# Chunk 0's Gram matrices and pairs moved from the start of the recurrence into the first stage

### What does this kernel compute?

```python
q = silu(_dconv_causal(x @ Wq, cqw, cqb))
k = silu(_dconv_causal(x @ Wk, ckw, ckb))
v = silu(_dconv_causal(x @ Wv, cvw, cvb))
...
a = jax.nn.sigmoid(x @ Wa + ba).reshape(b, s, NH, DV)
beta = jax.nn.sigmoid(x @ Wb + bb)
...
def step(St, inp):
    q_t, k_t, v_t, a_t, b_t = inp
    err = jnp.einsum('bhvk,bhk->bhv', St, k_t) - v_t
    St = a_t[..., None] * St - (b_t[..., None] * err)[..., None] * k_t[:, :, None, :]
    o_t = jnp.einsum('bhvk,bhk->bhv', St, q_t)
    return (St, o_t)
```

### Which lines change?

The order of the weights becomes A, V, K, Q, G. Behind the second G product of each head TensorE makes the four 32 by 32 Gram matrices of chunk 0 of that head; ScalarE copies them out and they are stored. In the last head k and the Gram matrices are stored ahead of A, and the compaction of chunk 0 is issued between the stores of r and vt. The recurrence starts with the loads of pairs, gates, v, and keys, in that order; its state products and starting values for chunk 0 (products with a state of zeros) are replaced by memsets on VectorE. The decays are staged in `kq[1]` instead of `Gm`.

```diff
-        A, V, Q, K, G = range(5)
-        YB = {V: 0, Q: 1, K: 0}
-        CV = {V: 0, Q: 1, K: 2}
+        A, V, K, Q, G = range(5)
+        YB = {V: 0, K: 1, Q: 0}
+        CV = {V: 0, K: 1, Q: 2}
...
                 sp.wait_ge(s_ng, h + 1)
                 store("ng")
+                def store_gram():
+                    sp.wait_ge(s_gk, h + 1)
+                    sp.dma_start(scr["gram"][0, 0:CH * HB * CH].rearrange("(j h x) -> h j x", j=CH, h=NH)[h, :, :], gk[:, :]).then_inc(s_st["gram"], 16)
+
+                if left == 0:
+                    sp.wait_ge(s_silu, 3 * h + 2)
+                    store("k")
+                    store_gram()
                 sp.wait_ge(s_pr, N_PR * (h + 1))
                 store("A")
...
+                if left == 0:
+                    sp.wait_ge(s_st["gram"], 16 * NH)
+                    with nc.allow_non_contiguous_dma(reason="compaction to the pairs, chunk 0"):
+                        compact_pairs(sp, scr, 0, s_st["gram"])
                 sp.wait_ge(s_vt, h + 1)
                 store("vt")
-                sp.wait_ge(s_silu, 3 * h + 2)
-                store("q")
+                if left:
+                    sp.wait_ge(s_silu, 3 * h + 2)
+                    store("k")
                 if left >= 2:
                     weights(h + 2)
                 sp.wait_ge(s_g, 4 * h + 8)
                 store("g")
+                if left:
+                    store_gram()
                 sp.wait_ge(s_silu, 3 * h + 3)
-                store("k")
+                store("q")
...
                 for b in range(B):
+                    if b == 2:
+                        act.wait_ge(s_gr, h + 1)
+                        if not first:
+                            act.wait_ge(s_st["gram"], 16 * h)
+                        nc.scalar.activation(gk[:, :], gram[0:CH, 0:B * CH], ACT.Copy).then_inc(s_gk, 1)
                     act.wait_ge(s_mm, TILES * h + PER_MAT * G + b + 1)
...
+            def grams(h, first):
+
+                pe.wait_ge(s_silu, 3 * h + 2)
+                if not first:
+                    pe.wait_ge(s_gk, h)
+                for b in range(B):
+                    k = outs["k"][:, 0, b, :]
+                    last = nc.tensor.matmul(gram[0:CH, CH * b:CH * (b + 1)], k, k, start=True, stop=True)
+                last.then_inc(s_gr, 1)
...
                         product(bank[j][:, :], mat, b).then_inc(s_mm, 1)
+                        if mat == G and b == 1:
+                            grams(h, first)
...
                 taps_of(V)
+                taps_of(K)
+                scaled_v(h)
                 taps_of(Q)
-                scaled_v(h)
-                taps_of(K)
                 split(G)
...
+def compact_pairs(sp, scr, c, sem):
+
+    row = HB * CH
+    off = [sum(BL - 1 - i for i in range(j)) for j in range(BL)]
+    for j in range(BL - 1):
+        first = j * row + j + 1
+        src = scr["gram"][c, first:first + NBL * (BL * row + BL)].rearrange("(n s) -> n s", n=NBL)[:, 0:row]
+        sp.dma_start(scr["pairs"][c, :, :, off[j]:off[j + 1]],
+                     src.rearrange("n (h t) -> n h t", t=CH)[:, :, 0:BL - 1 - j]).then_inc(sem, 16)
...
-        all_decays = Gm[:, :, :, :, :].rearrange("p g a i t -> p (g a i t)").rearrange("p (c x) -> p c x", c=NCH)
+        all_decays = kq[1][:, :, :, :].rearrange("p a h t -> p (a h t)").rearrange("p (c x) -> p c x", c=NCH)
...
+            load_gb(0, 0)
+            load(ng[:, :, :], "ng", 0, s_ngl)
+            load(vt[:, :, :], "vt", 0, s_vl)
             load_kq(0, 0)
             load_rr(0, 0)
+            load_gb(0, 1)
             sp.dma_start(all_decays, scr["r"][1, :, :, :, :, :].rearrange("c p h b n -> p c (h b n)")).then_inc(s_cr, 16)
-            for j in range(4):
-                write_gram(0, j, j)
-            load(vt[:, :, :], "vt", 0, s_vl)
-            compact(0)
-            load(ng[:, :, :], "ng", 0, s_ngl)
-            sp.wait_ge(s_gc, 16 * (BL - 1))
-            for n in range(NBL):
-                load_gb(0, n)
+            load_gb(0, 2)
+            load_gb(0, 3)
             sp.wait_ge(s_te, 8 + 4)
             sp.dma_start(scr["crow"].rearrange("c h v -> h c v"), decay_rows).then_inc(s_cr, 16)
             load_kq(1, 1)
...
-            for hf in range(2):
-                masked(8 + 2 * hf + 1, 0, hf)
             with_gates(0, 0)
+            masked(1, 0, 0)
             with_gates(0, 1)
+            masked(3, 0, 1)
             over_cycles(pool, cycle)
...
+            pe.wait_ge(s_te, 4)
             pe.wait_ge(s_kq[0], 32)
-            for j in range(4):
-                gram(0, j, 0, j)
-            pe.wait_ge(s_te, 4)
-            for j in range(4):
-                state_products(D_START - D_CH, D_S[j], 0, j, by=3 if j == 3 else 1)
+            for hf in range(2):
+                for j in range(2):
+                    key_product(0, 2 * hf + j, 0, 0, hf, j)
             pe.wait_ge(s_cr, 16)
...
-            for hf in range(2):
-                for j in range(2):
-                    key_product(0, 8 + 2 * hf + j, 0, 0, hf, j)
             over_cycles(pe, cycle)
...
+            nc.vector.memset(UT[:, 0:HALF, :], 0.0).then_inc(s_dp, 6)
+            nc.vector.memset(UT[:, HALF:HB, :], 0.0).then_inc(s_te, 4)
+            nc.vector.memset(W[:, 0:HALF, :], 0.0)
+            nc.vector.memset(O[0][:, 0:HALF, :], 0.0)
+            nc.vector.memset(y_of[0], 0.0).then_inc(s_de, 6)
+            first_v(D_START - D_CH, 0, 0)
             dve.wait_ge(s_rl[0], 32)
-            for j in range(4):
-                start(D_START - D_CH, 0, j, 3 if j == 3 else 1)
-            first_v(D_START - D_CH, 0, 0)
             over_cycles(dve, cycle)
```

More of the change, by code:

```diff
@@ L89, in projections @@
         beta = cv[0][0:NH, :, :]
+        gk = m.sb("gk", [CH, B * CH])
         ps = [m.ps(f"ps{i}") for i in range(8)]
+        gram = ps[5]
         s_const = m.sem("const")
@@ L107, in projections @@
         s_y = m.sem("y")
-        s_zero = m.sem("zero")
         s_tap = m.sem("tap")
@@ L111, in projections @@
         s_z = m.sem("z")
-        s_exp = m.sem("exp")
         s_a = m.sem("a")
@@ L118, in projections @@
         s_vt = m.sem("vt")
-        s_st = {n: m.sem(f"st_{n}") for n in ("q", "k", "ng", "vt", "A", "g", "r")}
+        s_gr = m.sem("gr")
+        s_gk = m.sem("gk")
+        s_st = {n: m.sem(f"st_{n}") for n in ("q", "k", "ng", "vt", "A", "g", "r", "gram")}
         x_rows = x.rearrange("b (s p) d -> (b s) p d", p=P)
@@ L139, in _ @@
                 sp.dma_start(x_in[:, i % 4, :, :], x_rows[i, :, :].rearrange("p (k d) -> p k d", k=KT)).then_inc(s_x[i % 4], 16)
-            sp.wait_ge(s_zero, 1)
+            sp.wait_ge(s_id, 3)
             sp.dma_start(w_in[:, 0, :, 0:NH], wb.rearrange("(k p) h -> p k h", p=P)).then_inc(s_wb, 16)
@@ L196, in _ @@
             for n in s_st:
-                sp.wait_ge(s_st[n], (32 if n == "r" else 16) * NH)
+                sp.wait_ge(s_st[n], (32 if n == "r" else 16) * NH + (16 * (BL - 1) if n == "gram" else 0))
         @block.gpsimd
@@ L201, in _ @@
             make_identity(nc, pool, ident, s_id)
-            nc.gpsimd.memset(w_in[:, 0, :, :], 0.0).then_inc(s_zero, 1)
+            nc.gpsimd.memset(w_in[:, 0, :, :], 0.0).then_inc(s_id, 1)
             for i in range(2):
-                nc.gpsimd.memset(y[i][:, :, 0:KW - 1], 0.0).then_inc(s_zero, 1)
+                nc.gpsimd.memset(y[i][:, :, 0:KW - 1], 0.0).then_inc(s_id, 1)
             nc.gpsimd.memset(r_out[:, :, :, :, :], 0.0).then_inc(s_g, 4)
@@ L225, in mul @@
                     return step(nc.gpsimd.tensor_tensor(out, in0, in1, ALU.mult))
-                pool.wait_ge(s_a, h + 1)
+                pool.wait_ge(s_a, 2 * h + 2)
                 if not first:
@@ L293, in rows @@
                         act.wait_ge(s_tap, 12 * h)
-                    if mat == K:
+                    if mat == Q:
                         act.wait_ge(s_tap, 12 * h + KW)
@@ L315, in head @@
                     act.wait_ge(s_ng, h)
-                nc.scalar.activation(ra[:, :, :], av[:, :, :], ACT.Exp, scale=-1.0).then_inc(s_exp, 1)
-                act.wait_ge(s_exp, h + 1)
+                nc.scalar.activation(ra[:, :, :], av[:, :, :], ACT.Exp, scale=-1.0).then_inc(s_a, 1)
+                act.wait_ge(s_a, 2 * h + 1)
                 nc.scalar.activation(av[:, :, :], av[:, :, :], ACT.Sigmoid).then_inc(s_a, 1)
@@ L320, in head @@
                 rows(V)
+                rows(K)
+                silu(V)
                 rows(Q)
-                silu(V)
-                rows(K)
-                silu(Q, "q")
+                silu(K, "k")
                 if not first:
@@ L330, in head @@
                 split(G)
-                silu(K, "k")
+                silu(Q, "q")
             head(0, True, True)
@@ L430, in taps_of @@
                     if mat == V:
-                        dve.wait_ge(s_zero, 3)
+                        dve.wait_ge(s_id, 5)
                     yy, out = y[YB[mat]], cv[n][:, :, :]
```

(46 more changed lines are left out.)

### What did one profiled run look like?

One profiled execution on the slowest core, in us unless ns is written; L12 is line 12 of the kernel. 1 busy time (PEld: TensorE's weight loads), 2 busy tenths in 40 slices (PEclk: granted clock), 3 DMA queues, 4 the chain that ended last, 5 costly groups with the idle time before them and its releaser, 6 DMA issues. The chain is left out here.

```text
span 2768.7 us, 50121 instructions
## 1 busy us (share of the span) xinstructions
PE 2549.2 (92%) x17682; PEld 2205.4 (80%) x17682; DVE 2039.8 (74%) x5887; ACT 1164.5 (42%) x2265; POOL 1439.3 (52%) x1216
## 2 busy tenths in 40 slices
PE   8999999999999589999999999999748897899999
PEld 6888888888888478888898888988637776788887
DVE  4777777677768369999999999999669895333333
ACT  4545444544454222332223322223568784433333
POOL 2644553455346489899998999988322220000000
PEclk9999999999999779999999999999769999999999
DMA  5466546654664765555556656655655544000000
GB/s 134 130 176 172 164 133 176 176 161 135 172 178 140 221 235 213 199 218 200 201 204 236 231 213 234 234 219 199 242 205 197 197 167 153 38 11 11 11 11 15
DMA packets 417317, 454.35 MB, mean 164 GB/s; under 512 B 122496, under 2 KB 367232, under 8 KB 393856
## 3 DMA queue, kind: packets, MB, share of 16 engines
q1 hardware_dynamic: 417152, 452.22, 48.8%
HBM read 321.49 MB, written 131.14 MB: 163 GB/s over the span
## 5 line engine op out<-in xcount | busy, mean ns | idle before, releaser
L355 PE MATMUL pa_ps<-pa_x_hi,pa_w_hi 128*128 128x512 f32 x1296 | 507.8, 392 | 8.2 <-DVE pa_w_lo L394 4.2
L355 PE MATMUL pa_ps<-pa_x_lo,pa_w_hi 128*128 128x512 f32 x1296 | 505.6, 390 | 0.0
L355 PE MATMUL pa_ps<-pa_x_hi,pa_w_lo 128*128 128x512 f32 x1296 | 505.5, 390 | 0.0
L438 DVE SCALAR_TENSOR_TENSOR pa_cv<-pa_y,pa_taps,pa_cv 128x2048 f32<-128x2048 f32 x144 | 359.1, 2494 | 17.8
L1188 DVE TENSOR_TENSOR pb_tmp<-pb_gb,pb_ps 128x112 f32<-128x112 f32 (+6 forms) x1792 | 327.8, 221 | 22.4 <-POOL pb_gb L786 18.1
L1193 DVE TENSOR_TENSOR pb_ps<-pb_ps,pb_tmp 128x112 f32<-128x112 f32 (+6 forms) x1792 | 330.3, 226 | 0.0
L786 POOL TENSOR_TENSOR pb_gb<-pb_gb,pb_ng 128x448 f32<-128x448 f32 (+6 forms) x448 | 319.4, 759 | 7.8 <-DMA pb_gb<-scratch_pairs 4.1
L355 PEld LDWEIGHTS pa_ps<-pa_x_hi,pa_w_hi 128*128 128x128 f32 x1296 | 243.9, 188 | 65.7 <-ACT pa_y L298 8.2
L770 POOL TENSOR_TENSOR all_res<-all_res,pb_crow 128x1024 f32<-128x1024 f32 x120 | 282.4, 2365 | 18.3 <-DMA pb_crow<-scratch_crow 18.3
L355 PEld LDWEIGHTS pa_ps<-pa_x_hi,pa_w_lo 128*128 128x128 f32 x1296 | 244.1, 188 | 51.0
L355 PEld LDWEIGHTS pa_ps<-pa_x_lo,pa_w_hi 128*128 128x128 f32 x1296 | 244.1, 188 | 50.2
(11 more groups left out here) (190 smaller groups left out, 5397.7 us busy)
## 6 DMA issues: line engine op xcount, KB each, us to landing
pb_crow<-scratch_crow SPq DMA_DIRECT2D x30, 2048.0 KB, 10.1
pb_gb<-scratch_pairs SPq DMA_DIRECT2D x64, 896.0 KB, 8.3
pa_o_ng<-scratch_beta SPq DMA_DIRECT2D x16, 1024.0 KB, 7.9
scratch_ng<-pa_o_ng SPq DMA_DIRECT2D x16, 1024.0 KB, 4.5
scratch_A<-pa_o_A SPq DMA_DIRECT2D x16, 1024.0 KB, 4.5
scratch_vt<-pa_o_vt SPq DMA_DIRECT2D x16, 1024.0 KB, 4.5
scratch_q<-pa_o_q SPq DMA_DIRECT2D x16, 1024.0 KB, 6.9
scratch_g<-pa_o_g SPq DMA_DIRECT2D x16, 1024.0 KB, 8.0
```

The source lines that it names most:

```text
L355: last = nc.tensor.matmul(out, w[:, mat, k, :], xx[:, k, b * S:(b + 1) * S], start=(k == 0 and n == 0), stop=(k == KT - 1 and n == 2))
L438: nc.vector.scalar_tensor_tensor(out=out, in0=yy[:, :, k:k + S], scalar=tap(k), in1=out, op0=ALU.mult, op1=ALU.add).then_inc(s_tap, 1)
```

### How long did it take before?

| | before |
|---|---|
| time, median of 3 | 2786.04 us |
| the profiled execution: time / span | 2770.43 us / 2768.7 us |
| PE, DVE, ACT, POOL busy | 92%, 74%, 42%, 52% of the span |
| granted TensorE clock, mean | 0.965 |
| last store of the first stage issued | 925.41 us |
| first load of the recurrence issued | 932.28 us |
| DMA from 960 to 980 us | 409 GB/s |

### What was expected?

It took TensorE's 20 products (54.4 us) and VectorE's equally long round to bind each first-stage head, then the recurrence's start-up. Terms -11 + 8 + 2 = -1 us, leaning slightly lower, gave 2783 us, range 2768 to 2798.

### Did it help?

Change in run time: +1.5%.

| | before | after |
|---|---|---|
| time, median of 4 | 2785.59 us | 2826.47 us |
| range | 2780.75 to 2790.62 us | 2822.11 to 2833.88 us |
| the profiled execution, span | 2768.7 us | 2820.4 us |

The change makes the kernel slower: the ratio is 1.0151, 95% interval 1.0129 to 1.0174.

What follows compares the result with a forecast made beforehand.

Steps and rivals of the forecast that it cites:

- slips by 6.5 us once: First stage: TensorE's Gram matmuls wait for the silu, delaying it 6.5 us a single time, then it runs at that offset.
- VectorE's wait for the beta broadcast absorbs it: First stage: VectorE's 9.81 us wait for beta takes up TensorE's 6.5 us offset.
- 2 us for all heads together: First stage: cost given to all heads, +2 us, four small products fitting the slack of under 1 us a head.
- crow: Recurrence start: GpSimd's first decay waits for crow, landing some 42.5 us after the barrier instead of 53.4, -11 us.
- The prediction's way to a slower end: First stage: TensorE's wait for the silu recurs in every head, 0.8 us in 16, giving 2797 us; slower had chance 0.20.
- 8 us for the later gates of the last head and the stores behind the compaction: Last head: gates some 3.6 us later, Gram store and seven compaction issues ahead of three large stores; barrier about 8 us later.
- the first decay comes 11 us nearer to the barrier: Recurrence start: the gain term, -11 us, though the first solve could start some 27 us earlier.
- The store and reload: Recurrence start: crow's store and read back find a shorter queue, about 17 us instead of 24.0.
- the work ahead of that store: Recurrence start: about 8.1 MB of loads, 20 us at 409 GB/s, and transposing the decays before crow's store; about 25.5 us.

### Why was the prediction wrong?

**Main cause.** The change is slower because TensorE, which works in order, waits for the silu of k before the Gram matmuls in 14 of the 16 heads. With that wait taken out of the changed kernel the time was 2785.67 us, a ratio of 1.0003 to before; with the wait alone put into the kernel before (there for the silu of q, in the place that k's has now) it was 2816.47 us. The wait lengthens a head of the first stage from 55.2 to 58.4 us, over the seven heads compared, and by the last head that makes 38.3 us (881.65 to 919.93), most of the 45.1 us by which the recurrence starts later.

**The step that failed** was that TensorE "slips by 6.5 us once", runs at that offset, and that VectorE's wait for the beta broadcast absorbs it, with 2 us for all heads together; it was 38.3 us. TensorE waited in 14 heads, 1.32 to 3.17 us each, and reached no steady offset. The wait was foreseen and its size in the trace of before read rightly (the silu of head 13 ended 6.1 us behind the second G product), but only one of the two paths from the A products was followed: to VectorE, where there is indeed room (it waited 9.81 us for beta). In seven heads VectorE waits 25.4 us for the A products, and 41.1 instead of 63.6 us for beta, so that path did absorb nearly all. The other goes from the A products through the sigmoid to GpSimd. GpSimd is idle half of a head, but the time at which it runs matters: its products had begun 7.0 us ahead of the end of VectorE's wait for beta, on average of seven heads, and now begin 2.8 us ahead of it. So more of them run beside VectorE's taps and weight splits, and a GpSimd copy of 0.69 us takes 2.75 us there. In seven heads VectorE was busy 16.9 us longer and waited 6.1 us for GpSimd, together about the 22.1 us lost. With GpSimd alone made late in the kernel before, by about 3.2 us, a head took 57.5 us. The heads of the changed kernel show it one by one: with GpSimd starting 4.71 us ahead, VectorE was through its taps 39.2 us after the beta-gated instruction, with 0.88 us ahead 42.4 us after it.

The Trainium skill, "SBUF — State Buffer", section "Who interferes with whom", says that a VectorE instruction with two SBUF inputs contends with a GpSimd instruction that reads SBUF, and the section "SBUF: two separate sides" that the port pair which the two share is held for a whole instruction. The trace agrees: each tap reads two SBUF tiles, and the copies beside taps took 2.75 us, about one tap of 2.8 us (2.44 us, a third of 7.32, with GpSimd at rest).

A longer round of VectorE also makes the next silu late, so TensorE does not settle: it waited 2.2 us on average of the seven heads. In one of them it waited 3.17 us, after which its matmuls took 0.63 us instead of 0.39 for about 3 us, at a granted clock of 0.50 instead of 1.00. The prediction's way to a slower end, the wait recurring in every head, was the right one; its size, 0.8 us, was the bare slack of TensorE against a round of fixed length, while the round itself grew.

**The end of the first stage.** The forecast was 8 us for the later gates of the last head and the stores behind the compaction. From the last head's beta-gated instruction to the first load of the recurrence it is 50.6 us before (881.65 to 932.28) and 57.5 us after (919.93 to 977.42), 6.9 us more: about right in size. How it divides is not shown: with the wait taken out of the changed kernel the same stretch was 53.2 us, with the Gram matmuls two products later 59.5 us.

**The start of the recurrence.** The forecast was that crow (the decays, transposed, stored and read back for GpSimd), not the first solve, sets the gain, and that the first decay comes 11 us nearer to the barrier. It came 8.4 us nearer (45.0 against 53.4 us), and GpSimd's last wait ahead of it, 14.37 us, was for crow: the mechanism holds, the size was a little high. The store and reload took 17.0 us (1005.51 to 1022.46), the forecast 17; the term that was mis-sized is the work ahead of that store, forecast at about 25.5 us and measured at 28.1.

What was not foreseen is that the gain is given back in chunk 0. From its first decay to that of chunk 1 it is 60.3 us before (985.72 to 1046.02) and 64.4 us after (1022.46 to 1086.90). The other runs agree: with the new start of the recurrence it took 66.2 us without the wait and 65.1 us with the Gram matmuls two products later; with the old start 58.3 us with the wait alone and 58.1 us with GpSimd late. The window view from the first decay on, in before and in after (the stretch, its length, then PE, PEld, DVE, ACT and POOL busy with their counts, the granted TensorE clock, the DMA share and GB/s):

```profile
985.72:1010.00 24.28, 20.67 (x243) 19.50 (x240) 16.29 (x98) 6.07 (x12) 24.28 (x23) 0.87 0.28 82
```

```profile
1022.46:1047.00 24.54, 21.62 (x128) 20.95 (x127) 8.70 (x45) 3.03 (x6) 22.68 (x21) 0.57 0.28 94
```

TensorE's granted clock is 0.57 instead of 0.87 of its 2.4 GHz, near its lower level of 1.2, and it does 128 matmuls where it did 243, in as many microseconds; VectorE is busy 8.70 us instead of 16.29. In the other two runs with the new start the clock there is 0.57 and 0.56, in the two with the old start 0.86 and 0.83. Further on in chunk 0 GpSimd waits 2.62 and 4.68 us for products of TensorE for which it did not wait before. In the 45 us ahead of that TensorE had been busy for 19.85 us, in the 53.4 us of before for 28.28, with the Gram matrices and state products that the change removed. That the missing work is what kept the clock low, and that the clock is the whole of what chunk 0 lost, was not tried. In the changed kernel without the wait gains and losses come to nothing: the recurrence begins 6.6 us later than before (938.91), the first decay comes at 984.15 instead of 985.72, and the whole time is the same within 0.4%.

### What carries over to other kernels?

A wait put into the stream of an in-order engine delays all that hangs on what follows it: follow every consumer of those results, not only the one whose slack is in sight, and ask which engines will then run side by side that had run apart. When two engines slow each other, work off the critical path can set the length of a round by its phase alone (57.5 us a head instead of 55.2 with GpSimd late); the busy time of an engine that grows at equal instruction counts gives it away. A dependency across engines is nearly free where its input has just come ready: the same Gram matmuls two products later cost 1.0 us of wait in seven heads instead of 15.2.

### What was not expected of the hardware?

The first stage depends on when GpSimd runs to a degree that the page's shares (52% busy) don't suggest: starting it about 3.2 us later in a 55 us round, with all work the same, raised its busy time from 27.0 to 31.8 us a head and VectorE's from 41.6 to 43.1 us (averages over seven heads), and cost 33.5 us in all (2818.68 against 2785.17).
